# Latent rows of the context by two transposes of the latent columns

**Trace summary.** How to read it: one execution, slowest core, us unless ns; L and a number is a source line. 1 busy time by engine, 2 the same in 40 slices (tenths; PEclk the granted TensorE clock), 3 DMA queues, 4 the chain that set the end, 5 groups by cost and what they waited for, 6 DMA issues and landing times.

```text
span 2401.4 us, 35542 instructions
## 1 busy us (share of the span) xinstructions
PE 2175.7 (91%) x11660; PEld 1576.9 (66%) x11661; DVE 965.1 (40%) x3159; ACT 578.5 (24%) x1738; POOL 382.4 (16%) x536
## 2 busy tenths in 40 slices
PE   5877998999899989998999899989998996899998
PEld 3555766777677766776777667767776774455554
DVE  0344344434453444344534443445344333222222
ACT  2121232212222322232223222322232232111111
POOL 0220121022112210221022102210221000111211
PEclk8978998989899989998999899989998998899999
DMA  8201100111011101110111011101100501433333
GB/s 300 70 18 44 37 35 1 45 62 36 1 45 62 36 1 46 62 36 1 45 62 36 1 46 62 36 1 45 53 1 1 231 20 50 140 61 61 63 66 60
DMA packets 34224, 124.82 MB, mean 52 GB/s; under 512 B 6221, under 2 KB 6861, under 8 KB 27566
## 3 DMA queue, kind: packets, MB, share of 16 engines
q1 hardware_dynamic: 25454, 99.36, 11.8%
q0 software_dynamic: 8320, 18.94, 4.2%
q10 hardware_dynamic: 288, 4.46, 0.5%
HBM read 97.23 MB, written 25.51 MB: 51 GB/s over the span
## 4 chain that ended last, share of the span: by engine, by line
PE 80%; DVE 10%; issue 4%; DMA 1%; ACT 1%; POOL 1%; SPq 0%; DVEq 0%; POOLq 0%; ACTq 0%
PE ps L462 36%; PE ps L840 7%; PE ps L821 5%; PE ps L822 5%; PE ps L812 4%; PE ps L601 4%; PE ps L528 3%; PE ps L828 2%; PE ps L641 2%; PE ps L558 2%; DVE space L1259 2%; DVE space L1261 2%; PE ps L559 2%; DVE space L1333 2%; PE ps L573 1%
## 5 line engine op out<-in xcount | busy, mean ns | idle before, releaser
L462 PE MATMUL ps<-space 128*128 128x256 f32 (+7 forms) x4720 | 1023.3, 357 | 47.7 <-DMA space<-in_ctxT 15.6
L462 PEld LDWEIGHTS ps<-space 128*128 128x128 f32 (+2 forms) x4720 | 734.7, 193 | 259.9 <-issue 121.3
L1104 ACT ACTIVATE space<-space 128x256 f32<-128x256 f32 x256 | 130.0, 508 | 715.4 <-DVE space L1339 704.6
L1339 DVE CUSTOM_DVE_ANT_0 space<-ps,space 128x256 f32<-128x256 f32 x256 | 108.3, 423 | 474.8 <-PE ps L822 463.4
L1333 DVE TENSOR_TENSOR space<-ps,space 128x256 f32<-128x256 f32 x256 | 108.3, 423 | 454.3 <-PE ps L812 453.3
L840 PE MATMUL ps<-space 128*128 128x512 f32 x512 | 284.6, 640 | 0.5 <-ACT space L1115 0.4
L821 PE MATMUL ps<-space 128*128 128x256 f32 x512 | 177.8, 432 | 12.2 <-issue 5.9
L822 PE MATMUL ps<-space 128*128 128x256 f32 x512 | 168.0, 413 | 0.0
L1609 POOL TENSOR_SCALAR space<-space 128x1 f32<-128x1 f32 (+1 forms) x80 | 20.7, 259 | 883.9 <-DVE space L1272 482.6
L1634 POOL TENSOR_TENSOR space<-space 128x1024 f32<-128x1024 f32 x40 | 86.8, 2172 | 464.2 <-DVE space L1225 464.2
L1115 ACT COPY space<-ps 128x128 f32<-128x128 f32 x256 | 67.9, 265 | 370.2 <-PE ps L462 370.2
(11 more groups left out here) (167 smaller groups left out, 2265.8 us busy)
## 6 DMA issues: line engine op xcount, KB each, us to landing
space<-in_w_experts SPq DMA_DIRECT2D x6, 2176.0 KB, 21.7
space<-routed_tokens SPq DMA_DIRECT2D x42, 258.0 KB, 2.6
space<-in_wk SPq DMA_DIRECT2D x8, 1024.0 KB, 4.8
space<-in_wv SPq DMA_DIRECT2D x8, 1024.0 KB, 5.8
space<-in_wr SPq DMA_DIRECT2D x8, 1024.0 KB, 4.7
space<-in_x SPq DMA_DIRECT2D x16, 512.0 KB, 3.6
space<-in_wg SPq DMA_DIRECT2D x8, 1024.0 KB, 5.6
space<-in_wo SPq DMA_DIRECT2D x8, 1024.0 KB, 4.8
```

The lines of the kernel that those rows point to most:

```text
L462: last = mm(dst, a, b, start=(n == 0), stop=(n == len(pairs) - 1))
L1104: fn(prob[u % 2], prob[u % 2], ACT.Exp, bias=negmax[:, u % 4:u % 4 + 1], scale=-1.0, accum_out=psumr[:, u % 4:u % 4 + 1]).then_inc(s["exp_ ...
L1339: nc.vector.tensor_tensor_reduce(out=prob[u % 2], in0=ps[:, score_bank(u, alone), 0:T], in1=bias[p][:, u // XH, :], scale=-1.0, scalar=BIG ...
```

**Old kernel.**

| | before |
|---|---|
| median of three runs | 2403.37 us (2402.74 to 2413.01) |
| the profiled execution, its span | 2403.22 us, 2401.4 us |
| TensorE busy | 2175.7 us, 91% |
| VectorE, ScalarE, GpSimd busy | 40%, 24%, 16% |
| chain of waits: TensorE, VectorE, ScalarE | 80%, 10%, 1% |
| granted clock of TensorE, mean | 0.94 |

**Task.**

```python
kv_c = kv @ W_kvc                                   # (8, 256, 128), kv is the context
q_c = q @ W_dq
q_nope = (q_c @ W_uq).reshape(b, lq, H, HD).transpose(0, 2, 1, 3)
k_nope = (kv_c @ W_uk).reshape(b, lk, H, HD)
v = (kv_c @ W_uv).reshape(b, lk, H, HD)
k_rope = _rope(kv_c @ W_kr, lk)
scores = (einsum('bhqd,bkhd->bhqk', q_nope, k_nope) + einsum('bhqr,bkr->bhqk', q_rope, k_rope)) * scale
...
out = einsum('bhqk,bkhd->bqhd', softmax(masked scores), v).reshape(b, lq, H * HD) @ W_o
```

**Patch.** The product `latent_rows` of unit 0 (eight products of a 128 by 128 context tile with 128 columns of weights) is gone. TensorE turns the two halves of `kvcT` in unit 1 instead, ahead of the transposes of the hidden tokens. ScalarE copies `kvcT` in unit 0 as before, and the rows in unit 1, ahead of the copies of the hidden columns. A semaphore for the columns, `kvcT_mm`, lets the loads go on; `kvcT_ready` starts the rotary keys and the transposes.

```diff
             def front_loads(n, m, r=None):
...
-                sp.wait_ge(s["kvc_mm"], n + 1)
+                sp.wait_ge(s["kvcT_mm"], n + 1)
...
-                accumulate(ps[:, 2, 0:T], [(wkvc[:, k, :], ctxT[:, k, :]) for k in range(KT)])
-
-            def latent_rows(n):
+                accumulate(ps[:, 2, 0:T], [(wkvc[:, k, :], ctxT[:, k, :]) for k in range(KT)]).then_inc(s["kvcT_mm"], 1)
+
+            def latent_rows(n, m):
+                pe.wait_ge(s["kvcT_ready"], n + 1)
                 for h in range(HALF):
-                    last = accumulate(ps[:, 2, T + h * P:T + (h + 1) * P],
-                                      [(ctxT[:, k, h * P:(h + 1) * P], wkvc[:, k, :]) for k in range(KT)])
+                    last = nc.tensor.transpose(ps[:, 2, T + h * P:T + (h + 1) * P], kvcT[m][:, h * P:(h + 1) * P], ident)
                 last.then_inc(s["kvc_mm"], 1)
             def rotary_keys(n, m):
-                pe.wait_ge(s["kvc_ready"], n + 1)
+                pe.wait_ge(s["kvcT_ready"], n + 1)
...
-                if u == 0:
-                    latent_rows(n)
-                elif u == 1:
+                if u == 1:
+                    latent_rows(n, m)
                     hidden_transposes(n)
...
             def latents(n, m):
+                act.wait_ge(s["kvcT_mm"], n + 1)
+                after(act, "pv_mm", (n - 1) * UNITS)
+                nc.scalar.copy(kvcT[m], ps[:, 2, 0:T]).then_inc(s["kvcT_ready"], 1)
+
+            def latent_rows(n, m):
                 act.wait_ge(s["kvc_mm"], n + 1)
-                after(act, "pv_mm", (n - 1) * UNITS)
-                nc.scalar.copy(kvcT[m], ps[:, 2, 0:T])
                 nc.scalar.copy(kvc[m].rearrange("p k n -> p (k n)"), ps[:, 2, T:2 * T]).then_inc(s["kvc_ready"], 1)
...
                 elif u == 1:
+                    latent_rows(n, m)
                     take_transposed(n, "h_transposed", hT[:, :, 1:T + 1], "h_ready")
```

More of the change, by code:

```diff
@@ L279, in program @@
             "wo_mm", "x1_ready",
-            "kvc_mm", "kvc_ready", "kr_mm", "kr_cos", "kr_sin", "kr_ready",
+            "kvcT_mm", "kvcT_ready", "kvc_mm", "kvc_ready", "kr_mm", "kr_cos", "kr_sin", "kr_ready",
             "seg_float", "late_set", "early_set", "bad_set", "bias_ready",
```

**Outcome.** The kernel now needs 0.58% less time.

The median fell from 2405.19 to 2391.56 us (14 executions of each; the ratio is 0.9942, 95% interval 0.9928 to 0.9955, that is 10.8 to 17.3 us less). The profiled execution took 2392.22 us.

The account below looks back on a forecast made before the run. TensorE was taken to set the pace around the change. Seven batches at 1.3 to 1.5 us (about 9.8) plus some 1.9 in the first made 11.7 us off 2403.37: 2391.8 us predicted, between 2384 and 2402.

Parts of the forecast that it names:

- The sum: Whole kernel: about 9.8 us from seven batches and some 1.9 us from the first, 11.7 us off 2403.37.
- 1.78 us for the passes, less 0.3 for a wait: Steady batch on TensorE: sixteen of twenty passes go, 1.78 us; 0.3 us lost as scores await VectorE's query head.
- The two transposes mostly hidden: Two transposes, 0.22 us, move one unit later into a stretch VectorE bounds up to the shifted mix; most hidden.
- 1.3 to 1.5: Net gain in us for each of seven batches after the first, about 9.8 us together.
- The row copy ahead of the hidden columns: ScalarE: the copy, about 0.38 us, and the transposes, 0.6 us together, fit into 1.09 us slack before VectorE.
- The first two batches: First: 2.8 us of rows' passes replaced by about 0.9, some 1.9 gained; second: among seven at 1.3 to 1.5.
- The clock: named as a risk: Less filled TensorE granted one hundredth below 0.94: 20 us more, about 2412 us net; slower by over 0.5%: chance 0.07.

**Why the prediction was right.**

The forecast was 2391.8 us and 2391.56 was measured, but an agreement to 0.2 us is luck. The sum was 11.7 us, taken from 2403.37 (2391.7 in fact; the text has 2391.8). Three things were off and cancelled: the schedule gave 2.3 us less than the sum said (9.4), the clock and what else is not in the sum gave some 4 us, and the kernel before, timed 14 times instead of three, was 1.8 us slower (2405.19).

**Main cause: sixteen passes left TensorE's path.** In a steady batch TensorE sets the pace where the product stood. The time from VectorE's query head of unit 1 (its step on one head's queries, which the scores need) to TensorE's low-rank passes, which wait for VectorE's shifted mix, fell from 11.72 to 10.48 us in each of six batches. With sixteen passes on constants put back in the same place, and all the rest of the change kept, it was 11.93 us. This is 9.4 of the 13.6 us measured (first batch 1.23, second 0.78, six times 1.23).

**1.78 us for the passes, less 0.3 for a wait: right.** The prediction took the passes for 1.78 us and gave away 0.3, as the scores would then wait for VectorE's query head. From one query head to the next the time fell by 1.46 us, so 0.32 was lost, and TensorE's weights for the scores show 0.26 us of idle time behind that query head. Two more transposes in that place left the stretch at 10.48 us: there is room for them.

**The two transposes mostly hidden: wrong.** They were said to fall into a stretch that VectorE bounds. It did, but TensorE had no slack there: behind the transposes in its order stand the scores of unit 2, and VectorE's row maximum, which comes just ahead of the shifted mix, now waited 0.39 us for these, where it had waited for no other engine before. With the transposes left out the stretch fell from 10.48 to 10.26 us, and with them moved one unit later, into a wait of TensorE, it was 10.26 as well: they cost their whole 0.22. So 1.24 us a batch came instead of 1.3 to 1.5. The row copy ahead of the hidden columns did fit into VectorE's slack, as was said.

**The first two batches: mis-sized.** The first was put at 1.9 us, by taking half of its 24 passes' 5.59 us for the rows. The eight column passes alone take 3.57 us there, as they ran at a granted clock of 0.50 (0.45 us each, where two passes of that size take 0.43 us at full clock), so only some 2.0 belonged to the rows, and 1.23 came through. The second was counted as a steady one, 1.4, and gave 0.78: it has no weighting of an earlier head between the query head and the scores, and TensorE's weights for the scores wait 0.71 us for VectorE instead of 0.26.

**The clock: named as a risk, but it helped.** A fall of the granted clock was named as the way to a slower kernel. In the timed executions the mean granted clock rose instead, from 0.9378 to 0.9398 in a second comparison of the two kernels, an estimated 3 to 4 us by the spread of the kernel before (1.5 to 2.0 us for each 0.001). The place that divides all profiled kernels lies behind the first routing logits, where TensorE's clock falls from 2.4 to 1.2 GHz (granted 0.50 of full speed). In the kernel before it stayed low over two mixing products, 3.78 us each; after the change it was back ahead of them, 1.99 us each, and the four units there took 34.7 in place of 40.3 us. This is not the whole account: the clock falls at some forty places, and in the two profiled executions the rest of the trace took back 4.0 of these 5.6 us, so that the spans differ by 11.0 us.

With the product put back and the transposes left in unit 1, the kernel was 3.9 us faster than before (0.5 to 7.2) in spite of its longer stretches, at 0.9396 against 0.9375. With the transposes moved one unit later it lost the clock's gain (0.9371) and took 2396.39 us, longer than the changed kernel's 2391.48 on the same chip, though its stretches are shorter. So the clock's part goes with where the work lies in time and not with less work.

The Trainium skill, page "TensorE: Matmul & The Clock Gate", section "Part 1: The HAM clock gate (the "warmup" mystery)", states that the gate has two states, 1.2 and 2.4 GHz, set by how busy TensorE has been recently, and that its watching is not tied to the kernel's start. The rows agree on the two states: 3.78 and 1.99 us for the same eight passes. No run here shows why 0.2 us of schedule decides how long the clock stays low; that stays open, and so does whether the same place is low in each timed execution, since only eight were profiled. A second comparison of the kernels before and after gave 14.0 to 21.7 us less, which is at the least about 1 us more than the 9.4 of the stretches and the 3 to 4 of the mean clock; this rest is not explained.

**What to carry to other kernels.**

Find the work that stands between the bounding engine's last wait and the operation that releases the next engine. Leaving out 1.78 us there gave 1.24: 0.32 went to a wait for the next engine in line, and 0.22 to the two transposes that replaced the work. Ask for small additions not only which engine bounds the stretch, but what stands behind them in their own engine's order: 0.22 us of transposes were free in one unit and fully paid in the unit before it. When a measured gain exceeds the sum of the changed stretches, compare unchanged work between the two traces, unit by unit, before crediting the change, and add up all of it: a difference found in one place may be taken back in others.

**What the runs showed of the hardware.**

The same eight passes of 32 by 128 weights took 1.99 or 3.78 us according to the granted clock. Where the transposes stood went with which of the two it was, in all eight profiles of six kernels. A straight line through the times and mean granted clocks of 17 executions of the kernel before on one chip has 2.0 us for each 0.001 of the clock, and 1.5 in 12 executions on another, so a difference of 0.002, some 3 to 4 us, is about a quarter of what this change brought. A product of 128 by 128 in float32 showed as two passes of 0.11 us and a transpose as one of 0.11 us, both at full clock.
